# Scores of the second query tile as three rounded products, with queries made three units ahead

## The chip, the cores and the metric

The kernel runs on one core of one Trainium2 chip. The metric is device time in microseconds of one execution, 882.83 as the median of three runs (882.65 to 883.41).

## The reference, cut to what matters

A transformer block with modulated layer norms: B = 16 batches of S = 256 tokens, D = 256. The attention is a latent one, with 16 heads, query width 192 and a latent of 64:

```python
q = rmsnorm(h @ wq_a.T) @ wq_b.T            # 16 heads of 128 + 64 (rope)
kv = h @ wkv_a.T                            # 64 latent + 64 rope key
k_nope, v = split(rmsnorm(kv[..., :64]) @ wkv_b.T)
scores = einsum(qf, kf) * SCALE             # qf, kf: nope part and rope part
probs = softmax(where(causal, scores, min))
x = x + gate_a * (probs @ v @ wo.T)
...
x = x + gate_b * ffn(modulated_layernorm(x))   # every token of a batch of 256 is selected
```

All of it is float32. The weights of `wkv_b` are folded into those of `wq_b` and `wo` at the start, so that a head's query and key are both 64 latent and 64 rope elements, 128 in all, and all heads share one key.

## The kernel before

Each engine has its own instruction stream, written out by hand, with semaphores between them. There are three stages: projections and folded weights of all batches (to about 85 us), attention (to about 680 us) and the feed-forward part. Attention is a loop over batches (`Fori(1, B - 1)`, the first and last written out), and in each over NP = 8 units p; a unit is a pair of heads (j = 0, 1), and u = 8b + p counts units. The work of a unit:

- `queries` (L559): ten matmuls make the latent and rope rows of a later unit's queries in PSUM bank 0. A float32 product is made from rounded operands (dtype float32r) as high x high + low x high + high x low.
- `rotate` (VectorE, L921): the cosine product and a shuffle from bank 0. `latent_rows` (ScalarE, L1298): copies of the latent rows to `query`; `finish_rope` (GpSimd, L1540): the rope rows, three instructions.
- `scores` (TensorE, L578): for each head, the first query tile against the first 128 keys (near) and the second tile against all 256 keys (far), as plain float32 matmuls. Each appears as two records in the profile. Bank 1 + j holds them.
- `masked` (VectorE, L907): scale, causal mask and row minimum, two instructions for each head. `exps` (ScalarE, L1308): the exponentials with their sums. `invert` (VectorE, L939) and `normalise` (GpSimd, L1552).
- `turn_probs` (L593): six transposes, two units later; `keep_pt` copies them to SBUF, one head on VectorE (L931) and one on ScalarE (L1320).
- Once for four units: `weigh` (L603) multiplies the latents with the turned probabilities of four units, at p = 1 and 5; `round_o` (ScalarE) and `split_o` (VectorE, L946) split the result in high and low parts, one half at p = 2 and 6, one at p = 3 and 7; `project` (L621) multiplies them with the output weights, 12 matmuls at p = 2 and 6, six at p = 3, 7, 0 and 4.
- Once for a batch: `swap_key`, `round_q` (ScalarE), `split_q` (VectorE, L896) for the next batch, `gate` (VectorE, L950) and `add_out` (GpSimd, L1584) for the last one.

SP's queue loads the modulation rows: `load_h` and `load_g` (L389 to L393). `carry_wait` is a one-element memset of VectorE that carries a wait for the custom instruction behind it.

## Time and profile before

| | |
|---|---|
| median of three runs | 882.83 us |
| profiled execution | 883.48 us |
| its span | 881.7 us |
| granted TensorE clock over the span | 1.00 |
| busy in the span, PE / DVE / ACT / POOL | 858.1 / 630.6 / 621.0 / 690.7 us |

The span is the time from the first to the last recorded instruction; 1.8 us of the execution's own time lie around it. PE is TensorE's matmuls, PEld its weight loads, DVE VectorE, ACT ScalarE, POOL GpSimd. Matmuls are pipelined: the recorded duration of one is longer than the distance to the next, so its cost on TensorE is read from the distance between two starts. On VectorE and ScalarE an instruction's successor can also start a little before its recorded end.

### The profile page before, as it was taken

Reading aid. Unit: us, or ns where it says so; the run is one execution under the profiler, and the core shown is the slowest. Engines: PE = TensorE matmul, PEld = TensorE weight load, DVE = VectorE, ACT = ScalarE, POOL = GpSimd, SP = SyncE. Lnnn points to the kernel's source line nnn. Section 1 sums busy time; section 2 is a strip of 40 time slices with the busy share of each in tenths; the row PEclk is TensorE's granted clock in tenths of the full one; section 3 lists DMA queues with packets and bytes.
Section 4 is the critical chain, followed back from the end, with each engine's and each line's share of the span. In section 5 each row is a group of like instructions: output and inputs, shape, how many; then the busy total and the mean of one; then the engine's idle time right before and its main releaser. Section 6 shows DMA issues by size and latency. Waiting matters only on the chain.

```text
span 881.7 us, 23982 instructions
## 1 busy us (share of the span) xinstructions
PE 858.1 (97%) x6856; PEld 782.6 (89%) x6856; DVE 630.6 (72%) x2704; ACT 621.0 (70%) x2109; POOL 690.7 (78%) x890
## 2 busy tenths in 40 slices
PE   6999999999999999999999999999998999999997
PEld 4677789999899998999989999899987999999997
DVE  6887667676676766767667676676767787777875
ACT  3687778777777777777777777777766655566553
POOL 2888888888988889888898888988887276767663
PEclk9999999999999999999999999999999999999999
DMA  9801000000000000000000000000003012211111
GB/s 316 253 2 45 1 3 8 0 6 0 6 6 0 6 0 6 6 0 6 0 6 6 0 6 0 6 6 0 6 1 115 13 60 59 59 55 46 49 46 42
DMA packets 20159, 27.63 MB, mean 31 GB/s; under 512 B 2240, under 2 KB 16320, under 8 KB 19616
## 3 DMA queue, kind: packets, MB, share of 16 engines
q1 hardware_dynamic: 19040, 26.81, 9.6%
q10 hardware_dynamic: 1056, 0.41, 0.2%
q0 software_dynamic: 32, 0.03, 0.1%
q8 instruction: 14, 0.23, 0.1%
q14 instruction: 17, 0.14, 0.1%
HBM read 22.99 MB, written 4.26 MB: 31 GB/s over the span
## 4 chain that ended last, share of the span: by engine, by line
PE 88%; POOL 4%; DVE 4%; issue 1%; ACT 1%; ACTq 0%; POOLq 0%; DVEq 0%
PE bank L589 18%; PE bank L617 10%; PE bank L448 10%; PE bank L449 10%; PE bank L450 10%; PE bank L600 9%; PE bank L568 3%; PE bank L574 3%; PE bank L569 3%; PE bank L575 3%; PE bank L570 3%; PE bank L486 2%; POOL probs L1559 1%; PE bank L670 1%; POOL rms_r L1500 1%
## 5 line engine op out<-in xcount | busy, mean ns | idle before, releaser
L1559 POOL TENSOR_TENSOR probs<-probs,row_inv 128x256 f32<-128x256 f32 (+1 forms) x256 | 210.1, 842 | 30.2 <-DVE row_inv L944 22.3
L1316 ACT ACTIVATE probs<-scored,row_min 128x128 f32<-128x128 f32 (+1 forms) x512 | 226.1, 445 | 1.2
L1326 ACT ACTIVATE pt<-bank 128x384 f32<-128x384 f32 x128 | 63.1, 493 | 117.9 <-PE bank L600 117.9
L916 DVE CUSTOM_DVE_ANT_0 scored<-bank,mask_pad 128x128 f32<-128x128 f32 x256 | 73.4, 287 | 99.4 <-issue 88.8
L1547 POOL TENSOR_TENSOR query<-pe_rot,pe_cos 64x256 f32<-64x256 f32 x128 | 92.9, 726 | 31.9 <-ACT query L1306 26.6
L589 PE MATMUL bank<-key_t,query 128*128 (+2 forms) x512 | 108.6, 335 | 1.7 <-POOL query L1549 1.6
L918 DVE CUSTOM_DVE_ANT_0 scored<-bank,mask_pad 128x256 f32<-128x256 f32 x256 | 107.4, 420 | 0.0
L600 PE MATMUL bank<-ident,probs 128*128 128x128 f32 x768 | 105.7, 274 | 1.5 <-DVE pt L937 1.0
L600 PEld LDWEIGHTS bank<-ident,probs 128*128 128x128 f32 x768 | 90.2, 141 | 17.8 <-POOL probs L1559 5.9
L589 PE MATMUL bank<-key_sw,query 128*128 (+2 forms) x512 | 104.7, 327 | 0.0
L1549 POOL TENSOR_TENSOR query<-pe_rot,pe_cos 64x256 f32<-64x256 f32 x128 | 94.1, 735 | 10.1
L1544 POOL TENSOR_TENSOR pe_rot<-pe_rot,rope 128x256 f32<-128x256 f32 x128 | 94.1, 735 | 9.8 <-DVE pe_rot L929 7.2
L1316 ACT ACTIVATION_READ_ACCUMULATOR probs<-scored,row_min 128x1 f32 x512 | 96.8, 189 | 0.0
L617 PE MATMUL bank<-pt,lat_now 128*64 128x256 f32 (+1 forms) x1024 | 90.3, 329 | 0.0
L928 DVE TENSOR_TENSOR pe_cos<-bank,rope 128x256 f32<-128x256 f32 x128 | 54.4, 425 | 48.8 <-PE bank L575 34.5
L568 PE MATMUL bank<-q_hi,wq_hi 128*128 128x256 f32 x256 | 83.1, 324 | 1.7 <-ACT query L1306 1.7
L617 PEld LDWEIGHTS bank<-pt,lat_now 128*64 128x64 f32 x1024 | 64.1, 137 | 22.8
L589 PEld LDWEIGHTS bank<-key_sw,query 128*128 128x128 f32 x512 | 77.3, 191 | 6.6
L1048 DVE TENSOR_TENSOR act_lo<-act_full,act_hi 128x512 fp32r<-128x512 f32 x64 | 60.4, 946 | 22.0 <-ACT act_full L1440 21.6
L448 PE MATMUL bank<-wq_hl,act_hi 128*128 128x256 f32 x256 | 73.6, 288 | 2.6 <-DVE act_lo L1048 2.5
L589 PEld LDWEIGHTS bank<-key_t,query 128*128 128x128 f32 x512 | 67.5, 190 | 8.5 <-issue 5.3
L448 PE MATMUL bank<-wout_hi,o_hi 128*128 128x256 f32 x256 | 72.6, 284 | 1.6 <-DVE o_lo L948 1.6
(168 smaller groups left out, 2692.3 us busy)
## 6 DMA issues: line engine op xcount, KB each, us to landing
mod_h<-mod_rows SPq DMA_DIRECT2D x16, 256.0 KB, 3.5
out_x<-f_out SPq DMA_DIRECT2D x15, 256.0 KB, 2.2
x_sb<-in_L_attn_hidden_states SPq DMA_DIRECT2D x3, 1024.0 KB, 15.5
mod_g<-mod_rows SPq DMA_DIRECT2D x16, 128.0 KB, 2.9
gate_a<-mod_rows SPq DMA_DIRECT2D x16, 128.0 KB, 2.9
qn_t<-in_L_ffn_w SPq DMA_DIRECT2D x2, 1024.0 KB, 7.6
wqn_nat<-in_wqn_rows SPq DMA_DIRECT2D x1, 1536.0 KB, 14.5
wmod_late<-in_L_wmod SPq DMA_DIRECT2D x1, 1024.0 KB, 12.5
```

The source lines that it names most:

```text
L448: mm(out_ap, lh, rh, start=start, stop=False, **kw)
L449: mm(out_ap, ll, rh, start=False, stop=False, **kw)
L568: mm(dst[tile], wq_hi0[:, w[tile]], q_hi0[:, :], start=(tile == 0), stop=False, skip_group_check=True)
L589: last = mm(bank[1 + j][:, q0:q0 + n], query[:, p % 2, j * S + q0:j * S + q0 + P], key, start=(q0 == 0), stop=True, skip_group_check=True)
L600: last = nc.tensor.transpose(bank[3 + j][:, n * P:n * P + P], probs[:, p % 2, j, n * P:n * P + P], ident[:, :])
L617: last = mm(bank[5 + i // 2][64 * j:64 * j + 64, (i % 2) * S + S - n:(i % 2) * S + S], lat_now[:, k * KL:k * KL + KL], pt[:, i, j, c0:c0 + ...
L918: v.tensor_tensor_reduce(out=o[:, P:SCORE], in0=s[:, P:SCORE], in1=mask_pad[:, :], scale=-SCALE, scalar=3.0e38, op0=ALU.add, op1=ALU.min, ...
L1316: last = a(probs[:, p % 2, j, c], scored[:, p % 2, j, c], ACT.Exp, scale=-1.0, bias=row_min[:, p % 2, n:n + 1], accum_out=row_sum[:, p % 2 ...
L1544: g.tensor_tensor(pe_rot[:, p % 2, :], pe_rot[:, p % 2, :], rope[:, S:2 * S], ALU.mult).then_inc(pool_step, 1)
L1547: g.tensor_tensor(query[0:64, p % 2, S:2 * S], pe_rot[0:64, p % 2, :], pe_cos[0:64, p % 2, :], ALU.add).then_inc(pool_step, 1)
L1549: g.tensor_tensor(query[64:128, p % 2, 0:S], pe_rot[64:128, p % 2, :], pe_cos[64:128, p % 2, :], ALU.add).then_inc(a_query, 1)
L1559: last = g.tensor_tensor(part, part, inv[:, :, t:t + 1].broadcast_to([P, 2, n]), ALU.mult)
```

## The change

The far scores become three rounded products each. For this the keys of a batch are split once into `key_hi` and `key_lo`, and in each unit the second tile of the queries into `late_hi` (ScalarE, `round_late`) and `late_lo` (VectorE, `split_late`). The near scores stay plain. Queries are made three units ahead instead of two, in four `query` buffers instead of two, and the rope and latent rows are finished two units ahead instead of one. On TensorE the order in a unit becomes near scores, turn, far scores, `weigh`, `queries`, `project`; before it was scores, turn, `queries`, `weigh`, `project`. On VectorE `keep_pt` comes first, `split_o` stands between the two heads of `masked`, and `split_late` comes behind `rotate`; on ScalarE and GpSimd the order changes as shown. The fourth query buffer shares memory with the gate rows `mod_g`, so their first loads wait for the last scores.

```diff
-                load_g(slot, slot)
...
+            sp.wait_ge(a_score, 2 * NP * B)
+            for slot in range(2):
+                load_g(slot, slot)
...
-            def scores(b, p, first=False):
+            def near_scores(b, p, first=False):
...
                 pe.wait_ge(a_query, u + 1)
+                pe.wait_ge(a_latq, u + 1)
...
+                    key = (key_t[:, bass.ds(b * S, P)], key_sw[:, bass.ds((b % 2) * S, P)])[j]
+                    mm(bank[1 + j][:, 0:P], query[p % 4][:, j * S:j * S + P], key, start=True, stop=True, skip_group_check=True)
+
+            def far_scores(b, p):
+
+                u = NP * b + p
+                pe.wait_ge(a_late, u + 1)
+                if p == 0:
+                    pe.wait_ge(k_split, 2 * (b + 1))
+                for j in range(2):
+                    cols = bass.ds((b % 2) * 2 * S + j * S, S)
+                    last = three(bank[1 + j][:, P:SCORE], (late_hi[:, p % 2, j, :], late_lo[:, p % 2, j, :]),
+                                 (key_hi[:, cols], key_lo[:, cols]), False, True, skip_group_check=True)
                     last.then_inc(a_score, 1)
...
-                    scores(b, p, first and p == 0)
+                    near_scores(b, p, first and p == 0)
...
                         turn_probs(*before(b, p, 2))
-                    if p + 2 < NP:
-                        queries(b, p + 2)
-                    elif not last:
-                        queries(b + 1, p + 2 - NP)
+                    far_scores(b, p)
                     if p % 4 == 1 and (not first or p >= 5):
                         weigh(*group(b, p, 5))
+                    if p + 3 < NP:
+                        queries(b, p + 3)
+                    elif not last:
+                        queries(b + 1, p + 3 - NP)
...
+            def split_key(b, half):
+
+                dve.wait_ge(k_hi_done, 2 * b + half + 1)
+                src = (key_t[:, bass.ds(b * S, S)], key_sw[:, bass.ds((b % 2) * S, S)])[half]
+                cols = bass.ds((b % 2) * 2 * S + half * S, S)
+                v.tensor_tensor(key_lo[:, cols], src, key_hi[:, cols].bitcast(F32), ALU.subtract).then_inc(k_split, 1)
+
+            def split_late(b, p):
 
                 u = NP * b + p
-                if not isinstance(b, int) or u >= 2:
+                dve.wait_ge(a_late_hi, u + 1)
+                src = query[p % 4].rearrange("p (j n) -> p j n", j=2)[:, :, P:S]
+                v.tensor_tensor(late_lo[:, p % 2, :, :], src, late_hi[:, p % 2, :, :].bitcast(F32), ALU.subtract).then_inc(a_late, 1)
...
             def attention(b, first=False, last=False):
                 for p in range(NP):
-                    masked(b, p)
+                    if p == 5 and not last:
+                        split_q(b + 1, 0)
+                    if not first or p >= 2:
+                        keep_pt(*before(b, p, 2))
                     if first and p == 0:
                         keep_k(B - 1)
-                    if not first or p >= 1:
-                        invert(*before(b, p, 1))
-                    if p == 5 and not first:
-                        gate(b - 1, 1)
+                    masked(b, p, 0)
                     if p % 4 in (2, 3) and (not first or p >= 6):
                         split_o(*group(b, p, 4 + p % 4), p % 4 - 2)
-                    if not first or p >= 2:
-                        keep_pt(*before(b, p, 2))
-                    if p + 2 < NP:
-                        rotate(b, p + 2)
+                    masked(b, p, 1)
+                    if p % 4 == 1:
+                        if p == 5 and not last:
+                            split_q(b + 1, 1)
+                        invert(b, p)
+                    if p + 3 < NP:
+                        rotate(b, p + 3)
                     elif not last:
-                        rotate(b + 1, p + 2 - NP)
+                        rotate(b + 1, p + 3 - NP)
+                    if p + 1 < NP:
+                        split_late(b, p + 1)
+                    elif not last:
+                        split_late(b + 1, 0)
...
+                    if p in (4, 5) and not first:
+                        gate(b - 1, p - 4)
+                    if p in (1, 4) and not last:
+                        split_key(b + 1, p // 4)
+                    if p % 4 != 1:
+                        invert(b, p)
...
+            def round_late(b, p):
+
+                u = NP * b + p
+                act.wait_ge(a_query, u + 1)
+                act.wait_ge(a_latq, u + 1)
+                if not isinstance(b, int) or u >= 2:
+                    act.wait_ge(a_score, 2 * (u - 1))
+                src = query[p % 4].rearrange("p (j n) -> p j n", j=2)[:, :, P:S]
+                a(late_hi[:, p % 2, :, :], src, ACT.Copy).then_inc(a_late_hi, 1)
...
                     if p + 1 < NP:
-                        latent_rows(b, p + 1)
+                        round_late(b, p + 1)
...
-                pool.wait_ge(a_latq, u + 1)
-                g.tensor_tensor(query[0:64, p % 2, S:2 * S], pe_rot[0:64, p % 2, :], pe_cos[0:64, p % 2, :], ALU.add).then_inc(pool_step, 1)
+                if not isinstance(b, int) or u >= 4:
+                    pool.wait_ge(a_score, 2 * (u - 3))
+                g.tensor_tensor(query[p % 4][0:64, S:2 * S], pe_rot[0:64, p % 2, :], pe_cos[0:64, p % 2, :], ALU.add).then_inc(pool_step, 1)
...
             def attention(b, first=False, last=False):
                 for p in range(NP):
-                    if p + 1 < NP:
-                        finish_rope(b, p + 1)
-                    elif not last:
-                        finish_rope(b + 1, 0)
                     if not first or p >= 1:
                         normalise(b, p - 1) if p else normalise(b - 1, NP - 1)
+                    if p + 2 < NP:
+                        finish_rope(b, p + 2)
+                    elif not last:
+                        finish_rope(b + 1, p + 2 - NP)
```

On ScalarE a unit before was `latent_rows(p + 1)`, `round_o`, `keep_pt(p - 2)`, `exps` of both heads; after it is `latent_rows(p + 2)`, `round_late(p + 1)`, `round_o`, `keep_pt(p - 2)` (first at p = 1 and 5), `exps`. `round_key`, a rounding of 128x256 for each half of the next batch's keys, comes at the end of p = 1. Queries(0, 2) are made before the first scores.

## Rows read from the trace of the kernel before

**Rows 1.** The page's chain of work that ended last, shares by engine.

```profile
PE 88%; POOL 4%; DVE 4%; issue 1%; ACT 1%; ACTq 0%; POOLq 0%; DVEq 0%
```

**Rows 2.** Busy time by stretch, here attention without its start, with clock, DMA share and GB/s.

```profile
120.00:690.00 570.00, 565.89 (x4666) 516.79 (x4665) 391.86 (x1962) 433.56 (x1516) 483.70 (x625) 1.00 0.03 8
```

**Rows 3.** Timeline of TensorE: start, duration, line, operands, count; units 6 and 1.

```profile
407.02 0.92 PE L589 MATMUL bank<-key_t,query 128*128 x4
...
410.27 0.28 PE L448 MATMUL bank<-wout_hi,o_hi 128*128 128x256 f32 x1
...
419.44 0.82 PE L589 MATMUL bank<-key_t,query 128*128 x4
420.09 0.82 PE L589 MATMUL bank<-key_sw,query 128*128 x4
420.75 0.86 PE L600 MATMUL bank<-ident,probs 128*128 128x128 f32 x6
421.36 0.37 PE L568 MATMUL bank<-q_hi,wq_hi 128*128 128x256 f32 x1
421.56 0.28 PE L569 MATMUL bank<-q_hi,wq_lo 128*128 128x256 f32 x1
421.68 0.28 PE L570 MATMUL bank<-q_hi,wq_hl 128*128 128x256 f32 x1
...
422.71 2.82 PE L617 MATMUL bank<-pt,lat_now 128*64 128x256 f32 x32
425.46 0.49 PE L589 MATMUL bank<-key_t,query 128*128 x2
```

**Rows 4.** Groups by line and form, 120 to 690 us: busy us, mean ns.

```profile
L1282 ACT ACTIVATE q_hi<-qn_t 128x256 fp32r x14 | 5.8, 416 | 0.0
```

**Rows 5.** Timelines of TensorE (first row) and VectorE, end of unit 5.

```profile
404.06 0.28 PE L575 MATMUL bank<-q_lo,wq_hl 128*128 128x256 f32 x1
404.38 0.42 DVE L928 TENSOR_TENSOR pe_cos<-bank,rope 128x256 f32<-128x256 f32 x1 [0.34 <-PE bank L575]
...
405.07 0.41 DVE L900 TENSOR_TENSOR q_lo<-qn_t,q_hi 128x256 fp32r<-128x256 f32 x1
406.17 1.09 DVE L904 TENSOR_TENSOR q_lo<-qn_t,q_hi 64x128 fp32r<-64x128 f32 x2 [0.69 <-ACT q_hi L1286]
```

**Rows 6.** Timeline of GpSimd, units 5, 6, 0 and 1.

```profile
404.56 1.81 POOL L1559 TENSOR_TENSOR probs<-probs,row_inv 128x256 f32<-128x256 f32 x2
406.34 0.77 POOL L1544 TENSOR_TENSOR pe_rot<-pe_rot,rope 128x256 f32<-128x256 f32 x1
...
411.10 1.27 POOL L1587 TENSOR_TENSOR x_sb<-x_sb,gated 128x512 f32 x1
...
419.06 1.61 POOL L1559 TENSOR_TENSOR probs<-probs,row_inv 128x256 f32<-128x256 f32 x2 [0.18 <-POOL query L1549]
...
423.07 1.61 POOL L1559 TENSOR_TENSOR probs<-probs,row_inv 128x256 f32<-128x256 f32 x2
```

**Rows 7.** Timelines of VectorE and TensorE, unit 6 of the last batch.

```profile
668.17 0.66 DVE L948 TENSOR_TENSOR o_lo<-bank,o_hi 128x512 fp32r<-128x512 f32 x1
668.89 0.39 PE L448 MATMUL bank<-wout_hi,o_hi 128*128 128x256 f32 x1 [0.80 <-DVE o_lo L948]
```

**Rows 8.** Timeline of VectorE, units 6 and 7: split_o, keep_pt, masked of both heads.

```profile
409.30 0.66 DVE L948 TENSOR_TENSOR o_lo<-bank,o_hi 128x512 fp32r<-128x512 f32 x1
409.88 0.55 DVE L937 COPY pt<-bank 128x384 f32<-128x384 f32 x1
...
412.56 0.29 DVE L916 CUSTOM_DVE_ANT_0 scored<-bank,mask_pad 128x128 f32<-128x128 f32 x1 [1.20 <-issue]
...
413.22 0.29 DVE L916 CUSTOM_DVE_ANT_0 scored<-bank,mask_pad 128x128 f32<-128x128 f32 x1
```

**Rows 9.** Start of attention: first scores on TensorE, latent_rows(0, 1) on ScalarE.

```profile
86.50 0.92 PE L589 MATMUL bank<-key_t,query 128*128 128x128 f32 x4 [0.27 <-POOL query L1549]
...
87.81 0.38 ACT L1306 ACTIVATE query<-bank 64x256 f32<-64x256 f32 x1
```

More of the change, by code:

```diff
@@ L992, in attention @@
                         low_w(1)
-                    if p == 4 and not first:
-                        gate(b - 1, 0)
-                    if p == 5 and not last:
-                        split_q(b + 1, 0)
-                        split_q(b + 1, 1)
             def chain(b, n, ins):
@@ L1091, in _ @@
             rotate(0, 1)
+            for half in range(2):
+                split_key(0, half)
+            split_late(0, 0)
+            rotate(0, 2)
             base = step[0]
@@ L1410, in _ @@
                     swap_key(0, b - 7)
+                if b == B - 2:
+                    for half in range(2):
+                        round_key(0, half)
+            round_late(0, 0)
             keep_q(B - 2)
             keep_latent(0)
+            latent_rows(0, 1)
             attention(0, first=True)
```

89 lines of the change are left out of this document (63 added, 26 removed).

## The prediction

> **What bounds the kernel now.** I read the chain that ended last first, then the engines' busy time by stage, and then the timelines of all engines over one batch in the middle of attention. The chain runs over TensorE for 88% of the span [rows 1]. In the attention stretch alone it idles 4 us of 570, while GpSimd is busy 85%, ScalarE 76% and VectorE 69% [rows 2]. The reader should see in the TensorE timeline that a unit (one pair of heads, index p) has no gap: scores take 1.31 us, the six turns of the probabilities 0.61, the ten query matmuls 1.35, the latents' product 2.75, and the next scores follow [rows 3]. Four units last from 407.02 to 425.46, 18.44 us; a batch is 36.9, sixteen batches 590. So a microsecond less on TensorE counts fully, unless another engine is then late, and every new wait of TensorE counts as well.
>
> **What the change saves.** One head's scores of 128 + 256 columns take 0.65 us (419.44 to 420.09) [rows 3]. By columns the near tile is 0.22 and the far tile 0.43 or 0.44, so far tiles cost 0.87 us a unit. Rounded matmuls of 128x256 start 0.12 us apart [rows 3], so six of them cost 0.71. The first rounded matmul behind plain ones takes 0.20, not 0.12; that extra 0.08 moves from the queries to the far scores. In the long units (p = 1 and 5) the weigh step has such a change of kind on both sides before and after, so no more is paid. Saved: 0.16 us x 128 units = 20.5 us. With nothing late, a batch would be 35.6 us.
>
> **What it adds to other engines.** ScalarE gets `round_late` in each unit and two `round_key` in each batch. The nearest row is a rounding of 128x256 at 0.42 us [rows 4]: 4.2 us a batch on 28.0 (76% of 36.9) is 32.2 of 35.6, so it fits. VectorE gets ten subtractions of 128x256 a batch (`split_late` x8, `split_key` x2). The nearest row is L900 with 0.41 us [rows 5]: 4.1 on 25.4 is 29.5, which fits too. From above these are bounded by the second half of `split_q` part 1, which is smaller and yet took some 0.73 us (below). GpSimd's arithmetic is unchanged. One round of normalise and rope work takes 4.01 us (419.06 to 423.07) and `add_out` 1.27 [rows 6]: 33.4 us a batch. Throughput is enough everywhere; what remains is order.
>
> **The wait for `a_late`.** In a long unit the queries now come behind weigh and are the last thing on TensorE. VectorE's queue holds `rotate(p+3)`, which needs them, and behind it `split_late(p+1)`, which the next unit's far scores need. Count from the end of the queries' slot. VectorE starts 0.20 us later (the last L575 starts at 404.06, its slot ends at 404.18, pe_cos starts at 404.38) [rows 5]. pe_cos and the shuffle take 0.69 to the next start (405.07) [rows 5], and the subtraction 0.41: it ends at 1.30. TensorE starts 0.06 after VectorE's end (668.17 + 0.66 = 668.83 against 668.89) [rows 7], at 1.36. Near scores and turns fill only 0.44 + 0.61 = 1.05. TensorE waits 0.31 us in units 2 and 6 of each batch, 31 times (the last batch has no queries at p = 5): 9.6 us. In the other units `project` or 0.7 us of it lies in between, and `split_late` is in time by 0.4 or more.
>
> **The wait for `a_olo`.** Behind `split_late(2)` VectorE has `split_key`, `keep_pt`, `masked` of head 0, and only then `split_o`, for which `project` in the same unit waits. From the same zero: 0.20 + 0.69, subtraction 0.34 to the next start, `split_key` 0.34, `keep_pt` 0.55, `masked` 0.66, `split_o` 0.66 to its end [rows 5, 7, 8]. That is 3.44, and TensorE starts at 3.50. It arrives there at 0.31 + 0.44 + 0.61 + 0.79 + 1.18 = 3.33. That is 0.17, and a restart costs 0.10 (four matmuls behind a wait take 0.92 us, without one 0.82) [rows 3, 9]. In unit 6 `gate`, of the same 128x256, stands for `split_key`, with the same result. Before, `split_o` was over at 409.96 and the first project matmul ran at 410.27 [rows 3, 8]: 0.3 us of cover, which the 0.5 to 0.7 us of new VectorE work use up. 0.27 x 30 = 8.1 us.
>
> **VectorE against GpSimd.** The new subtractions read both inputs from SBUF; `masked`, `keep_pt`, `rotate` and `split_o` read at least one from PSUM. The trace has such subtractions in unit 5 only, and both sides pay there: normalise takes 1.81 us instead of 1.61 when L900 falls into it [rows 5, 6]. The two L904 (64x128, so each alone at most L900's 0.41, and by size about 0.35) together take 1.09 us: the second stands while GpSimd's L1544 of 406.34 runs [rows 5, 6]. So a hit costs VectorE up to 0.38 us and GpSimd 0.20. The same pattern comes at the seam of units 1 and 2: `split_late(2)` starts, the rotation releases L1544 on GpSimd, and `split_key` comes behind it. That is 0.38 more on the way to `split_o`, x14 = 5.3 us. At unit 6, normalise(5) runs when `split_late(6)` comes; I take 0.2 us x15 = 3.0 (bounds 0 and 0.6). In unit 3 `split_o` is just in time; I take 0.1 us a batch, 1.6 us (bounds 0 and 0.4). The Trainium skill, page "SBUF — State Buffer", section "Who interferes with whom", states that a VectorE instruction with two SBUF inputs contends with a GpSimd instruction that reads SBUF and that the later one fully blocks until the first is over; the rows agree in direction, and GpSimd's 0.20 us for a 0.41 us instruction is less than a full block. By that rule taken whole the sum would be the third rival's, below.
>
> **The edges.** Queries(0, 2) move ahead of the first scores. They wait for latent_rows(0, 1), which ended at 88.2, so near scores start near 89.5 instead of 86.5 [rows 9], with 1.2 us of queries done ahead: about +1.5 us. At the end, the last `invert` comes ahead of `normed2(1)` and two `low_w`, up to 1.6 us earlier; but the last turn waits for `keep_pt` behind further `low_w`, so I give -1. In the last batch the units without queries wait 0.80 us for o_lo already (668.89) [rows 7]; there the saving is lost, +0.5. The two loads of mod_g now wait for the last scores on SP's queue, and `next_h(0)` is behind them; the first user of the latter comes behind the last normalise, a row scaling and a shift on GpSimd, the users of the former behind the whole first feed-forward block. I cost them at nothing; if that cover is gone, 1 to 2 us. The four query buffers and the lag of three cost nothing themselves; they replace the wait for `a_latq` on GpSimd, which is not on the path.
>
> **Sum.** -20.5 + 9.6 + 8.1 + 5.3 + 3.0 + 1.6 + 1.5 - 1 + 0.5 = +8.1 us. The profiled execution took 883.5 us (span 881.7), so 891.6; the median of the runs is 0.65 lower, 891.
>
> **Rivals.**
> - *Only the first wait is real (faster).* VectorE has `split_o` done by 3.33 us and its subtractions meet GpSimd in gaps. Then the sum is -20.5 + 9.6 + 1 = -9.9: 873. It needs VectorE to be 0.2 us quicker between rotation and `split_o`. It turns into a gain as soon as all waits of a half batch sum to under 0.6 us; the exact amount of VectorE's queue decides it, and 0.31 + 0.27 = 0.58 is right at that point. For it: VectorE stands idle for 178 us of the 570 [rows 2], so there is room between its instructions. With the `a_late` wait hidden too it is 862, the floor.
> - *Gain and waits cancel.* No collisions, both waits as computed: -20.5 + 9.6 + 8.1 + 1 = -1.8 to +1: 881 to 884.
> - *GpSimd becomes the bound.* Each of the ten new subtractions holds GpSimd for its whole 0.41 us: 33.4 + 4.1 = 37.5 a batch, and with half a microsecond of waits for `invert` and rotation 38.0 against 36.9: +1.1 x 16 = +18: 901; with twice these waits 909. Against it: the hit in the rows costs 0.20.
>
> **Numbers.** Forecast (slower) 0.43, its own range 886 to 898; only the first wait 0.34; cancel 0.11; GpSimd 0.12. A measurement of this kernel can tell about 0.2% (1.8 us) from no change. Slower 0.43 + 0.12 + 0.02 = 0.57, within 0.08, faster 0.35. For 8 in 10 the range must take in most of the fast case and part of GpSimd's: 868 to 905.
>
> **What the profile would show.** A far-score group of six rounded matmuls of 0.12 us, a gap of some 0.3 us ahead of it in units 2 and 6 released by late_lo, a second gap ahead of L448's successor released by o_lo, and normalise at 1.8 us in most units. A period of eight units near 37.4 us means I am right; 36.2 or less means the collisions and the o_lo wait were imagined. The forecast fails if VectorE's instructions run closer together than in unit 5, or if GpSimd is in its own waits when they come.

## The result and the profile after

The changed kernel takes 922.38 us (median of four runs, 920.69 to 922.54) against 882.81 for the kernel before beside it: ratio 1.0443, 95% interval 1.0425 to 1.0461. It is slower by 39.6 us, where 8 were forecast. Its profiled execution has a span of 920.2 us.

The page's chain of work that ended last, shares by engine, and the busy time of attention without its start (columns: stretch, its length, busy PE, PEld, DVE, ACT, POOL with counts, clock, DMA share, GB/s):

```profile
PE 78%; DVE 10%; issue 4%; ACT 2%; POOL 2%; DMA 1%; DVEq 0%; ACTq 0%; SPq 0%; POOLq 0%
```

```profile
120.00:690.00 570.00, 541.48 (x4716) 503.27 (x4716) 464.34 (x2059) 483.71 (x1616) 473.77 (x605) 1.00 0.01 3
```

Against [rows 1, 2] TensorE's share of the chain falls from 88% to 78% and VectorE's rises from 4% to 10%. TensorE now idles 28.5 us of 570, where it idled 4. GpSimd is less busy than before (473.8 against 483.7 us), so it hasn't become the bound.

The weigh step comes twice in a batch, and its starts cut attention into stages that can be compared. The table is worked out from them, in us of the profiled executions:

| | span start to first weigh | 15 batches, each | last two weighs apart | last weigh to the end |
|---|---|---|---|---|
| before | 109.4 | 36.91 | 19.0 | 199.6 |
| after | 112.3 | 38.72 | 27.5 | 199.6 |
| d1 | 112.3 | 36.45 | 22.5 | 199.6 |
| d2 | 111.9 | 36.46 | 20.2 | 199.6 |

Of the 38.5 us more of span, 27.0 are in the loop, 2.9 at the start and 8.6 at the end of attention. The feed-forward part is the same. Some 1.5 us of the start and 1.9 of the end are a lower clock of TensorE (last section).

The seam of units 1 and 2 on TensorE, where [rows 3] showed no gap (start, duration, line, operands, count, and in brackets the idle time before it with its releaser):

```profile
441.59 2.82 PE L646 MATMUL bank<-pt,lat_now 128*64 128x256 f32 x32
444.35 0.39 PE L587 MATMUL bank<-q_hi,wq_hi 128*128 128x256 f32 x1
...
445.63 0.38 PE L608 MATMUL bank<-key_t,query_n 128*128 x2
445.85 0.39 PE L608 MATMUL bank<-key_sw,query_n 128*128 x2
446.07 0.82 PE L629 MATMUL bank<-ident,probs 128*128 128x128 f32 x6
447.96 0.39 PE L467 MATMUL bank<-key_hi,late_hi 128*128 x1 [1.07 <-DVE late_lo L950]
448.18 0.28 PE L468 MATMUL bank<-key_hi,late_lo 128*128 x1
...
448.78 0.28 PE L587 MATMUL bank<-q_hi,wq_hi 128*128 128x256 f32 x1
...
450.47 0.39 PE L467 MATMUL bank<-wout_hi,o_hi 128*128 128x256 f32 x1 [0.35 <-DVE o_lo L992]
```

The six rounded far scores take 0.82 us (447.96 to 448.78), as computed. Ahead of them TensorE waits 1.07 us for `late_lo`, and ahead of `project` 0.35 for `o_lo`. The view of TensorE's waits for 120 to 660 us puts all of its waits in a line each (us in total, times, longest):

```profile
PE bank L467 <- DVE late_lo L950: 22.6, 27, 1.1
PE bank L467 <- DVE o_lo L992: 5.0, 14, 0.4
```

These waits are counted from the modelled end of the matmul before, so they come out too small. The weight load ahead of the far scores waits longer:

```profile
PEld bank L467 <- DVE late_lo L950: 29.0, 27, 1.3
```

From start to start, the turns in front of these scores take 1.88 us in unit 2 and 1.46 in unit 6, for 0.57 elsewhere. So the wait for `late_lo` costs 1.31 and 0.89 us, 2.2 us a batch.

The same seam on VectorE, to be laid beside [rows 5, 8], and on GpSimd, beside [rows 6]:

```profile
445.92 0.42 DVE L972 TENSOR_TENSOR pe_cos<-bank,rope 128x256 f32<-128x256 f32 x1 [0.80 <-PE bank L594]
...
446.61 1.29 DVE L950 TENSOR_TENSOR late_lo<-query_n,late_hi 128x256 fp32r<-128x256 f32 x1
447.83 0.96 DVE L943 TENSOR_TENSOR key_lo<-key_t,key_hi  x1
448.70 0.55 DVE L981 COPY pt<-bank 128x384 f32<-128x384 f32 x1
...
449.74 0.68 DVE L992 TENSOR_TENSOR o_lo<-bank,o_hi 128x512 fp32r<-128x512 f32 x1
```

```profile
446.01 1.61 POOL L1654 TENSOR_TENSOR probs<-probs,row_inv 128x256 f32<-128x256 f32 x2
447.58 0.92 POOL L1638 TENSOR_TENSOR pe_rot<-pe_rot,rope 128x256 f32<-128x256 f32 x1
```

The first of these rows holds two instructions. The second of the two by itself:

```profile
446.58 1.04 POOL L1654 TENSOR_TENSOR probs<-probs,row_inv 128x512 f32<-128x512 f32 x1
```

This is the main reading of the trace. `late_lo` is a subtraction of 128x256 that takes 0.41 us when GpSimd is quiet (451.58 in the next unit). Here it starts at 446.61, just behind the start of GpSimd's instruction of 446.58 to 447.62, and ends at 447.90, 0.28 us behind that instruction's end. `key_lo` behind it starts in GpSimd's next instruction, which ends at 448.50, and ends at 448.78, again 0.28 behind. That instruction of GpSimd takes 0.92 us where 0.73 is its undisturbed length. The two together cost VectorE 1.4 us more than their 0.82.

This is the rule of the whole stretch. Of its 118 `late_lo`, 93 start while an instruction of GpSimd runs. In 79 of these more than 0.1 us of it is left, and 74 of the 79 end 0.28 us behind its end. The other five start within 0.02 us of GpSimd's, and ten more just ahead of it. These 15 take their 0.41 us, and GpSimd's instruction 1.0 instead of 0.73. The groups (line, operands, count, busy us, mean ns):

```profile
L950 DVE TENSOR_TENSOR late_lo<-query_n,late_hi 128x256 fp32r<-128x256 f32 x88 | 58.5, 665 | 0.0
L943 DVE TENSOR_TENSOR key_lo<-key_t,key_hi x14 | 13.4, 959 | 0.0
```

ScalarE's part at the same seam: `round_o` comes behind the latent rows of unit 4's queries, which wait for the rotation, and so the way to `o_lo` starts at 447.98.

```profile
446.75 0.38 ACT L1382 ACTIVATE query_n<-bank 64x256 f32<-64x256 f32 x1 [1.23 <-DVE pe_rot L973]
447.14 0.38 ACT L1383 ACTIVATE query_n<-bank 64x256 f32<-64x256 f32 x1
447.54 0.42 ACT L1373 ACTIVATE late_hi<-query 128x256 fp32r<-128x256 f32 x1
447.98 0.60 ACT L1418 ACTIVATE o_hi<-bank 128x512 fp32r<-128x512 f32 x1
```

The end of attention, in the order of VectorE, SP's queue, ScalarE and TensorE:

```profile
696.32 1.13 DVE L950 TENSOR_TENSOR late_lo<-query_n,late_hi 128x256 fp32r<-128x256 f32 x1
698.79 0.41 DVE L1000 TENSOR_TENSOR gated<-bank,gate_a 128x256 f32<-128x256 f32 x1
```

```profile
699.37 0.33 SPq L416 DMA_DIRECT2D gate_a<-mod_rows  x1
699.97 0.40 SPq L422 DMA_DIRECT2D qn_t<-in_L_ffn_w  x1
```

```profile
705.81 1.15 ACT L1475 ACTIVATE wq_hi<-qn_t 128x512 fp32r<-128x512 f32 x2 [2.78 <-DMA qn_t<-in_L_ffn_w]
```

```profile
701.49 0.39 PE L467 MATMUL bank<-wout_hi,o_hi 128*128 128x256 f32 x1 [2.69 <-DVE o_lo L992]
...
708.22 0.39 PE L467 MATMUL bank<-wout_hi,o_hi 128*128 128x256 f32 x1 [3.23 <-DVE o_lo L992]
...
714.23 0.58 PE L467 MATMUL bank<-h_hi,wq_hi 128*128 128x256 f32 x1 [3.23 <-DVE h_lo L1094]
```

The second half of `gate(14)` now comes behind `late_lo` and the variance of unit 5. SP's queue loads the next `gate_a` only behind it, and the first feed-forward weights behind that. ScalarE waits 2.78 us for those weights with `round_o` of unit 7 queued behind it. TensorE waits 9.2 us at three places where before it waited 2.7 (two of 0.80 for `o_lo`, one of 1.08 for `h_lo`).

### The profile page after: what moved, and what is told of

The parts are those of the page before. It is cut to its first block, busy times and chain, and to the rows that moved or that the text cites. A ratio compares the mean times of both kernels' runs of the same rounds, so it can differ in the third digit from the quotient of the medians.

```text
span 920.2 us, 25441 instructions
## 1 busy us (share of the span) xinstructions
PE 859.1 (93%) x7112; PEld 793.1 (86%) x7112; DVE 730.2 (79%) x2864; ACT 693.4 (75%) x2269; POOL 700.3 (76%) x890
## 4 chain that ended last, share of the span: by engine, by line
PE 78%; DVE 10%; issue 4%; ACT 2%; POOL 2%; DMA 1%; DVEq 0%; ACTq 0%; SPq 0%; POOLq 0%
PE bank L467 14%; PE bank L468 12%; PE bank L469 12%; PE bank L646 9%; PE bank L629 7%; PE bank L608 5%; PE bank L587 3%; PE bank L593 3%; PE bank L594 3%; PE bank L589 3%; PE bank L588 3%; PE bank L505 2%; DVE late_lo L950 2%; DVE key_lo L943 1%; DVE o_lo L992 1%
## 5 line engine op out<-in xcount | busy, mean ns | idle before, releaser
L1654 POOL TENSOR_TENSOR probs<-probs,row_inv 128x256 f32<-128x256 f32 (+1 forms) x256 | 207.3, 830 | 75.6 <-DVE row_inv L988 62.7
L467 PE MATMUL bank<-key_hi,late_hi 128*128 (+1 forms) x256 | 83.4, 326 | 27.1 <-DVE late_lo L950 26.8
L1638 POOL TENSOR_TENSOR pe_rot<-pe_rot,rope 128x256 f32<-128x256 f32 x128 | 100.0, 781 | 1.4 <-DVE pe_rot L973 1.3
L981 DVE COPY pt<-bank 128x384 f32<-128x384 f32 x128 | 70.6, 551 | 27.0 <-PE bank L629 26.0
L467 PE MATMUL bank<-wout_hi,o_hi 128*128 128x256 f32 x256 | 77.6, 303 | 11.1 <-DVE o_lo L992 11.0
L1644 POOL TENSOR_TENSOR query_n<-pe_rot,pe_cos 64x256 f32<-64x256 f32 x96 | 75.4, 785 | 7.5
L1642 POOL TENSOR_TENSOR query_n<-pe_rot,pe_cos 64x256 f32<-64x256 f32 x96 | 71.4, 744 | 12.3 <-POOL pe_rot L1638 4.6
L587 PE MATMUL bank<-q_hi,wq_hi 128*128 128x256 f32 x256 | 75.8, 296 | 3.4 <-ACT query_n L1383 3.2
L467 PEld LDWEIGHTS bank<-key_hi,late_hi 128*128 128x128 f32 x256 | 48.3, 189 | 35.5 <-DVE late_lo L950 35.5
L1099 DVE TENSOR_TENSOR act_lo<-act_full,act_hi 128x512 fp32r<-128x512 f32 x64 | 60.6, 948 | 21.7 <-ACT act_full L1534 21.4
L467 PE MATMUL bank<-h_hi,wq_hi 128*128 128x256 f32 x256 | 73.7, 288 | 3.2 <-DVE h_lo L1094 3.2
L468 PE MATMUL bank<-h_hi,wq_lo 128*128 128x256 f32 x256 | 73.3, 286 | 0.0
## 6 DMA issues: line engine op xcount, KB each, us to landing
wmod_late<-in_L_wmod SPq DMA_DIRECT2D x1, 1024.0 KB, 12.8
```

The source lines that it names most:

```text
L467: mm(out_ap, lh, rh, start=start, stop=False, **kw)
L468: mm(out_ap, ll, rh, start=False, stop=False, **kw)
L587: mm(dst[tile], wq_hi0[:, w[tile]], q_hi0[:, :], start=(tile == 0), stop=False, skip_group_check=True)
L1638: g.tensor_tensor(pe_rot[:, p % 2, :], pe_rot[:, p % 2, :], rope[:, S:2 * S], ALU.mult).then_inc(pool_step, 1)
L1644: g.tensor_tensor(query[p % 4][64:128, 0:S], pe_rot[64:128, p % 2, :], pe_cos[64:128, p % 2, :], ALU.add).then_inc(a_query, 1)
L1654: last = g.tensor_tensor(part, part, inv[:, :, t:t + 1].broadcast_to([P, 2, n]), ALU.mult)
```

## The experiments

All times are medians; ratios are to the kernel before, run beside, with a 95% interval. The kernel before took 882.7 to 883.3 us beside all of them. "After" is the changed kernel. The edits named e, c, d and f start from it, those named b from the kernel before.

### What the second SBUF input costs

**e1**: after, with an instruction of one SBUF input in place of the two kinds of new subtraction.

```diff
-                v.tensor_tensor(late_lo[:, p % 2, :, :], src, late_hi[:, p % 2, :, :].bitcast(F32), ALU.subtract).then_inc(a_late, 1)
...
+                    last = v.bn_stats(bn_junk[:, 0, :], query[p % 4][:, P:P + S])
```

The stand-in begins with the third unit, for the keys with the third batch; from there on the low parts are not computed.

> The changed kernel with the subtractions of split_late and split_key (from unit 2 and batch 2 on) replaced by a batch-norm statistics instruction of the same 256 elements, which reads one SBUF tensor and writes six values; so late_lo and key_lo keep their first contents. All waits and the order stay. Theory L (the collision of two-input instructions with GpSimd carries most of the loss): the instruction in late_lo's place takes 0.41 us in all units, the waits for it shrink from 0.6 and 1.1 us to about 0.3, the o_lo wait to under 0.3, a batch from 38.8 to about 37.0 us: 892 to 898. Theory O (the place in the queue, behind a rotation that waits for the last queries, carries it): the collisions are a small part, a batch stays above 38 us: 910 to 920.

Measured 900.73 us, ratio 1.0200 (1.0183 to 1.0217): 21.7 us less than after, with 37.60 us a batch. TensorE's wait ahead of the far scores falls from 22.6 us in 27 to 5.3 in 28. Of these 21.7 us, 16.8 are in the loop, where the change had lost 27.0. The rest is not all the second input's: at the start e1 has no stretch at the lower clock, and its attention begins 1.2 us earlier. So more than half of the loop's loss hangs on the second input; 18 us of the whole are left.

**b1** and **b2**: an extra instruction in each unit of the kernel before, behind `rotate`, which nothing waits for.

```diff
+                    v.tensor_tensor(junk[:, p % 2, :], mask_pad[:, :], rope[:, 0:S], ALU.subtract)   # b1
+                    v.bn_stats(junk[:, p % 2, 0:6], rope[:, 0:S])                                    # b2
```

> The kernel before the change with one more subtraction of 128x256 in each unit on VectorE, behind rotate; it reads two constant SBUF tensors and nothing waits for it. Theory L: the instruction takes 0.6 to 0.7 us in the mean instead of 0.41, with the longest over 1.2, and GpSimd's instructions grow by 0.1 to 0.2 us a unit; the time rises by 0 to 15 us, since VectorE and GpSimd have room but their results come later. Without a collision: 0.41 us everywhere, and the time as before, 883.

> The same place and the same 256 elements as the run before, but a batch-norm statistics instruction with one SBUF input. Both theories: 0.41 us in every unit, GpSimd unchanged; the time rises by no more than VectorE's 0.35 us a unit in front of masked costs, 883 to 886. Its difference to the run before is the price of the second SBUF input.

b1 takes 890.13 us, 1.0080 (1.0063 to 1.0097), b2 883.04, 1.0002 (0.9992 to 1.0011). An instruction of VectorE of the same size is free with one SBUF input and costs 7.1 us with two. The two groups, b1's first:

```profile
L984 DVE TENSOR_TENSOR junk<-mask_pad,rope 128x256 f32<-128x256 f32 x121 | 81.2, 671 | 0.0
```

```profile
L984 DVE BATCH_NORM_STATS2 junk<-rope 128x6 f32<-128x256 f32 x121 | 49.9, 413 | 0.0
```

Alone both take 0.41 us at the shortest. With one input the longest of 121 is 0.42, with two it is 1.40. GpSimd pays less: from b2 to b1 its long normalisation (128x512) goes from a mean of 1.04 to 1.12 us, its rope product from 0.75 to 0.81. Of the 7.1 us, 5.5 are in the loop; TensorE waits there for the normalised probabilities, 2.3 us in 13 from 120 to 660 us.

The stand-in also writes less, 6 values instead of 256. That this isn't the cause is shown by an instruction of the changed kernel that writes the same 128x256 into SBUF, but reads one of its inputs from PSUM. It is never over 0.43 us, though 88 of the 118 start while GpSimd runs:

```profile
L972 DVE TENSOR_TENSOR pe_cos<-bank,rope 128x256 f32<-128x256 f32 x118 | 49.7, 421 | 29.3 <-PE bank L594 28.4 <-POOL query L1644 0.8
```

### What the order of the queues costs

**e2**: on VectorE `split_late(p + 1)` ahead of `rotate(p + 3)`.

```diff
+                    split_late(b, p + 1)
                     rotate(b, p + 3)
-                    split_late(b, p + 1)
```

> The changed kernel with split_late(p+1) ahead of rotate(p+3) on VectorE. Theory O: the waits for late_lo of 0.6 and 1.1 us a batch vanish, since the subtraction runs while weigh and the queries run; rotate is late by at most 0.4 us, which nothing waits for: 895 to 905. Theory L: the subtraction still meets GpSimd in most units, and what it loses now delays rotate and split_o instead: 912 to 922.

914.75 us, 1.0360 (1.0343 to 1.0377). The waits for `late_lo` are gone from the view of waits, but those for `o_lo` are now 12.2 us in 35 where they were 5.0 in 14: of 22.6 us only 7.6 came out. A wait that is removed uncovers the next one on the same way. The six executions of e2 lie between 909.5 and 915.2 us, and the trace is that of the fastest, so differences to e2 are uncertain by some 5 us.

**e5**: e1 and e2 together.

> The two edits of the first and second kernel together: one-input instructions, and split_late's place ahead of rotate. Both theories: no wait for late_lo; the o_lo wait under 0.3 us. If both causes are real and add up, the loop comes to its TensorE work, 35.7 to 36.3 us a batch: 872 to 884. If the order alone were the cause, this is equal to the second kernel; if the collision alone, equal to the first.

902.32 us, 1.0210 (1.0192 to 1.0227), the same as e1. With the stretch gone the place of `split_late` doesn't matter, so what is left of e1's loss lies elsewhere in the order.

**e6**: e2, and on ScalarE at p = 2 and 6 `round_o` of the first half ahead of `latent_rows`. **e7**: e6, and `gate(b - 1, 1)` right behind `masked` of unit 5.

```diff
+                    if p % 4 == 2 and (not first or p >= 6):
+                        round_o(*group(b, p, 6), 0)
                     latent_rows(b, p + 2)
                     round_late(b, p + 1)
...
                     masked(b, p, 1)
+                    if p == 5 and not first:
+                        gate(b - 1, 1)                                   # e7
```

> The changed kernel with split_late ahead of rotate, and on ScalarE round_o of the first half ahead of latent_rows(p+2) in units 2 and 6. Theory Q (what is left of the loss is a chain of queues: the rotation of a long unit's queries releases latent_rows, behind which round_late and round_o wait, then split_o, then project): both o_lo waits of 0.5 us a batch go, and 38.1 us a batch become 37.2 or less: 898 to 903. Rival (the o_lo wait is VectorE's own queue, keep_pt and masked ahead of split_o, stretched by GpSimd): under 0.3 us a batch, 910 to 915.

> As the run before, and gate(b-1, 1) behind masked of unit 5, where it was before the change. Tail theory: in the last batch SP's load of the first feed-forward weights waits for this gate, and ScalarE for the load, and this is most of the 6 to 8 us by which the last two latents' products stand further apart than before the change: that distance comes down from about 25.2 to 19 to 21 us, the time is 4 to 6 us under the run before. Rival: the load is not on the path, and the time is within 1 us of it.

e6 takes 898.01 us, 1.0169 (1.0152 to 1.0185), e7 895.46, 1.0144 (1.0127 to 1.0161). `round_o` needs only weigh, which is over 1.3 us before the queries are; behind `latent_rows` it waits for the rotation of these queries as well. That was worth 16.7 us between the medians, and 12.0 in the loop of the two traces (38.08 to 37.28 us a batch). The gate took the last two weighs from 25.97 to 22.95 us apart and little else, 2.5 us in all.

**e3**: after, with the queries ahead of weigh again on TensorE, as before.

```diff
+                    queries(b, p + 3)
                     weigh(*group(b, p, 5))
-                    queries(b, p + 3)
```

> The changed kernel with weigh behind queries again, as it was before the change. Theory O: the rotation can start 2.75 us earlier against the next unit, so late_lo is never waited for: 895 to 905; split_o gets its input 1.2 us later, so the o_lo wait may grow to some 0.5 us in four units a batch. Theory L: GpSimd and VectorE meet as often as before: 915 to 925.

955.47 us, 1.0824 (1.0805 to 1.0842). My expectation was badly wrong. TensorE now waits 23.4 us in 26 for ScalarE's latent rows and 12.8 in 13 for `q_lo`; ScalarE's `round_o` waits for the later weigh with everything queued behind it. The clock has a part too: it is at the lower level for a stretch in 13 of the 15 batches, and these take 40.9 to 42.1 us but for the last one, the two without it 39.6 and 39.7. With the other orders as they are in this kernel, a lag of three goes better with weigh first.

**o1**: the new order alone. The far scores are plain, at the same place behind the turn. Queries and keys are not rounded or subtracted for them, nor waited for.

```diff
-                    last = three(bank[1 + j][:, P:SCORE], (late_hi[:, p % 2, j, :], late_lo[:, p % 2, j, :]),
-                                 (key_hi[:, cols], key_lo[:, cols]), False, True, skip_group_check=True)
+                    last = mm(bank[1 + j][:, P:SCORE], query[p % 4][:, j * S + P:j * S + S], key, start=False, stop=True, skip_group_check=True)
```

> The changed kernel with plain far scores: the new order, the four query buffers and the lag of three are kept, and the far scores are plain float32 matmuls at the same place behind the turn; late_hi, late_lo, key_hi and key_lo are not made. Theory: the new order alone costs only its edges, +1.5 to +3 us at the start and up to 3 at the end, and what a batch lost it lost through the new instructions: 36.9 us a batch, 884 to 889 in all. Rival 'the order by itself is bad' (queries last in the long unit, so that rotation, latent rows and round_o are late for the next unit): waits for o_lo or query stay in units 2 and 6 and the batch takes 37.5 or more, 893 to 900.

897.24 us, 1.0167 (1.0152 to 1.0183): the rival. The new order costs 14 us with none of the new instructions: 8.7 in the loop (37.49 us a batch), and 4.6 between the last two weighs (23.5). No wait over 0.2 us is in its loop. The view of TensorE shows the 0.58 us of a batch as slots that are each a little longer: a long unit takes 6.08 us for 5.99 before, the unit behind it 4.80 and 4.91 for 4.68. In that unit `project` takes 1.53 us for 1.42, which is the 0.1 of a restart: it still waits for `o_lo`, too shortly for the view. The first weigh is at 108.8, earlier than before (109.4).

**c1**: e7 with e1's one-input instruction.

> e7 with the one-input stand-in for the subtractions of the late queries and the keys (bn_stats of 256 elements, from the third unit and the third batch on; the low parts are then not computed). e7 took 895.5 us. Theory 'two independent causes' (the order of the queues, which e6 and e7 mended, and the second SBUF input, which stretches late_lo while GpSimd works): what is left over the 883 of before is mostly the second input, so 882 to 888, with the o_lo wait of unit 2 or 6 gone. Rival 'one cause' (the stretched subtractions only hurt through the order of the queues, already mended): 892 to 896, as e7.

879.77 us, 0.9965 (0.9953 to 0.9977), 36.32 us a batch. With the order mended, the second input is worth 15.7 us, 14.5 of them in the loop (37.29 to 36.32 us a batch), and without it the idea of the change gives a gain. One cause isn't enough: e7 alone is at 895, e1 alone at 901.

### Which instruction it is

**d1**: e7 with the first half of `split_key` at p = 3. **f1**: the same on after, with nothing else. **f2**: on e2.

```diff
-                    if p in (1, 4) and not last:
-                        split_key(b + 1, p // 4)
+                    if p in (3, 4) and not last:
+                        split_key(b + 1, p - 3)
```

> e7 (895.5 us), with the first half of split_key at p = 3 in place of p = 1. At p = 1 it stands ahead of keep_pt, masked and split_o of unit 2, and key_lo took 1.10 us there while GpSimd normalised (the other half, at p = 4, 0.75). Theory: o_lo then comes 0.7 to 1.1 us earlier in unit 2 and the only wait of TensorE that is left in a batch (0.38 us and 0.1 for the restart, 14 times, 5.1 us of waiting) is gone: -6 to -8 us, 887 to 889. Rival: the subtraction now meets normalise at p = 3 and pushes what is behind it by as much, same as e7.

> The changed kernel with the first half of split_key at p = 3 in place of p = 1 and nothing else. Theory: key_lo (0.96 us in unit 2) no longer stands ahead of split_o, whose wait was 0.35 us a batch and 0.1 for the restart; the two waits for late_lo (1.07 and 0.64 us) come from the subtraction of the queries behind the rotation and stay: 6 to 12 us less than the change, 910 to 916. Rival: key_lo was the common cause of what followed (as in e7, where it was worth 12 us though the wait shown was 5): 900 to 908.

> e2 (914.75 us: split_late ahead of rotate) with the first half of split_key at p = 3. Theory: the rest of the way to o_lo (rotation, latent rows, round_late, round_o, split_o) is as in e2 and keeps a wait in units 2 and 6: e2 less 8 to 12, 903 to 907. Rival: with key_lo away the order of round_o no longer matters: 886 to 892.

d1 takes 883.25 us, 0.9994 (0.9986 to 1.0003); f1 916.55, 1.0380 (1.0363 to 1.0396); f2 903.83, 1.0238 (1.0222 to 1.0255). One subtraction a batch, moved by two units, gives 12.2 us in e7, 10.9 in e2 and 5.8 in after, where the two waits for `late_lo` stay as they were (22.6 us in 28). The 10.9 are from e2's median, which is uncertain as said above. The two groups of d1 and the same one of e7 last:

```profile
L950 DVE TENSOR_TENSOR late_lo<-query_n,late_hi 128x256 fp32r<-128x256 f32 x90 | 53.6, 596 | 0.3 <-ACT late_hi L1375 0.3
L943 DVE TENSOR_TENSOR key_lo<-key_t,key_hi x14 | 5.7, 404 | 0.0
```

```profile
L943 DVE TENSOR_TENSOR key_lo<-key_t,key_hi x14 | 15.2, 1087 | 0.0
```

At p = 3 `key_lo` meets no work of GpSimd and takes 0.40 us; at p = 1 in e7 it took 1.09 each time, on the way to `split_o`. The gain is more than the wait shown (5.1 us in 14). From the starts of the near scores on TensorE, unit 2 takes 5.21 us in e7 (432.90 to 438.11) and 4.57 in d1 (426.01 to 430.58), unit 0 4.05 in e7 (422.91 to 426.96) and 3.80 in d1 (452.63 to 456.43); unit 7 3.93 and 3.85, and the others agree within 0.03. That is the 0.84 us of a batch, to within the error of such a count: 0.64 where `key_lo` stood, of which 0.38 is the wait shown and the rest restarts and waits too short for the view, and 0.33 in units 7 and 0. In unit 0 of e7 the queries are held for some 0.2 us by ScalarE's latent rows, which d1 doesn't show; why the rows are late there I can't say.

### Fewer rounded products

**c3**: e7 with plain far scores, beside the near ones, at p = 2 and 6, and no rounding or subtraction for these. **c4**: also at p = 7 of the last batch. **d3**: d2 (below) with the same as c3.

```diff
+def plain(p, last=False):
+    return p in (2, 6)
...
-                    far_scores(b, p)
+                    if not plain(p, last):
+                        far_scores(b, p)
```

> e7, but in the units behind weigh (p = 2 and 6) the far scores stay plain float32 matmuls and stand with the near ones, so that the late queries of these units need no rounding, no subtraction and no wait; six of eight units have three rounded products. Theory: these two units hold the waits of a batch and the subtractions that fall into normalise, and both go with them. TensorE then needs 35.9 + 2 x 0.16 = 36.2 us a batch against 36.9 before: -10 us in the loop, +3 at the start, +2 to 4 at the end: 875 to 880, faster than before. Rival: the remaining subtractions with two SBUF inputs hold split_o and masked up as before: 886 to 893.

> c3 with plain far scores in the last unit (p = 7) of the last batch too, where ScalarE waited 2.9 us for GpSimd's rope rows of unit 7 before it could turn to the copies and exponentials of unit 6. Theory: the end of attention gets 1 to 3 us shorter, the rest is as c3. Rival: the end is set by the loads and splits of the feed-forward weights: same as c3.

> d2 with plain far scores in units 2 and 6, as c3 has them. In c3 the only waits of a batch were 0.33 and 0.24 us for o_lo, each with a restart of TensorE, and key_lo took 1.01 us ahead of the first. Theory (fewer subtractions with two SBUF inputs, and key_lo out of the way): the wait in unit 2 goes, that in unit 6 stays, so 37.57 - 0.45 = 37.1 us a batch, no better than d2 since the two plain units also lose their saving: 888 to 892. Rival: both waits go and the batch is 36.4: 879 to 882, faster than before.

c3 takes 898.43 us, 1.0175 (1.0161 to 1.0188), c4 897.85, 1.0173 (1.0160 to 1.0187), d3 896.28, 1.0150 (1.0136 to 1.0165). I forecast 875 to 880 for c3. In all three TensorE waits for `o_lo` 28 times, 7.7 us in d3 even with `key_lo` gone from the way, and the batch stays at 37.6. The runs exclude that the count of subtractions sets the time, since two fewer in each batch made d2 slower by 17 us. The trace of d3 shows what came in their place. The plain far scores stand ahead of the turn, and `keep_pt`, which is first in VectorE's queue, needs the turn (unit 2, rows of TensorE and VectorE in order of time):

```profile
396.58 0.82 PE L622 MATMUL bank<-key_sw,query_n 128*128 x4
397.24 0.82 PE L645 MATMUL bank<-ident,probs 128*128 128x128 f32 x6
397.86 0.56 DVE L998 COPY pt<-bank 128x384 f32<-128x384 f32 x1 [0.84 <-PE bank L645]
399.64 0.39 PE L480 MATMUL bank<-wout_hi,o_hi 128*128 128x256 f32 x1 [0.31 <-DVE o_lo L1009]
```

The unit begins at 395.93, so the turn starts 1.31 us into it and `keep_pt` 1.93. In d2 these are 0.44 and 1.06, with no wait in front of `keep_pt`. `masked`, `split_o` and `project` follow later, and units 2 and 6 take 5.24 and 5.23 us for d2's 4.56 and 4.74: 1.2 us a batch, about the whole difference. No run moves the turn alone.

### The end of attention

**d2**: d1, with `normed2(1)` moved from ahead of the weights' and h's split to between the last two `keep_pt`. **b3**: the same edit in the kernel before.

```diff
                     if last and p == NP - 1:
-                        normed2(1)
                         low_w(0)
                         low_w(1)
...
             keep_pt(B - 1, NP - 2)
+            normed2(1)
             keep_pt(B - 1, NP - 1)
```

> d1, and in the last unit VectorE splits the first feed-forward weights and h ahead of normed2(1), which comes between the last two keep_pt. In e7 and in c1 TensorE waits 3.24 us for h_lo, behind normed2(1) at 1.74 us and the weights' split at 1.81. Theory: 1.5 to 2 us less than d1, 885.5 to 887.5. Rival: normed2 is late for the second block of the feed-forward part, same as d1.

> The kernel before with d2's edit at the end of attention: the first feed-forward weights and h are split ahead of normed2(1), which comes between the last two keep_pt. TensorE waits 1.08 us for h_lo there (3.24 in d1, where the edit gave 3.7 us). Theory: the edit gives at most 1.3 us here, 881.5 to 883, and d2 stays ahead of it by its loop. Rival: it gives the same 3.7 us, 879.5, and d2 is no better than it.

d2 takes 879.55 us, 0.9958 (0.9945 to 0.9971), and b3 882.53, 0.9994 (0.9984 to 1.0003). d2 is the version that computes everything and beats both kernels: 0.4% under before, 4.6% under the change as it was made. In d2's trace TensorE's wait for `h_lo` is 1.21 us, in d1's 3.24. The edit gives 3.7 us between the medians, but d1's executions lie in two groups (881.1 to 881.6 and 883.2 to 884.5), and the traces show 2.3 us of it at the end. Since the edit alone gives the kernel before nothing that can be told from no change, d2's lead comes from its loop (36.46 against 36.91 us a batch, 6.7 us of 15 batches), less 2.5 at the start and 1.2 at the end.

## Why the prediction was wrong

The sign was right and the size was not; the forecast of 891 missed by 31 us, and its range by 17.

**The saving** held in its sum, in part by luck. A batch of d1 without its short waits is 5.94 + 4.41 + 3.71 + 3.71 us for half of it, and twice that is 35.5; 35.6 was predicted. A short unit saves the 0.16 us that were computed (3.87 to 3.71), a long one only 0.05 (5.99 to 5.94). The prediction said that no more is paid there for changes of kind, but before the change weigh had plain scores behind it, and now it has rounded matmuls on both sides. This costs 0.2 us a batch, 3 us in all. The kernel before had as much in units 2 and 6, where its scores took 1.41 us instead of 1.31, and the 35.5 leave such losses out. The restart after a wait costs TensorE 0.1, as the prediction took it.

**The wait for `a_late`** was counted as 0.31 us at 31 places, 9.6 us. The view shows 22.6 us at 27 places of the loop, 1.07 in unit 2 and 0.64 in unit 6. From start to start, as the prediction counts, it is 1.31 and 0.89, some 33 us in 15 batches. The count from the queries' end was right to 0.1 up to the start of `late_lo` (0.29 + 0.69 for 0.20 + 0.69); the term that failed is the 0.41 for the subtraction, which is 1.29 there. The prediction had seen that `split_late(2)` stands next to GpSimd's work, but it placed the hit behind it, on `split_key`, with 0.38.

**The wait for `a_olo`** was 8.1 us for 30 places. It shows 5.0 us at 14, with 0.1 for each restart 6.4, and from start to start 0.62 in unit 2, some 9 us in 15 batches. The size is near by luck: the prediction had the wait in unit 6 as well and 0.38 more for `key_lo`, and e2 shows that it was capped by the wait in front: without that one it is 12.2 at 35.

**VectorE against GpSimd** is the step that failed. It gave the collisions 0.38, 0.2 and 0.1 us, 9.9 us in all, from a hit on an instruction of half the length, and only 3.0 of it where `split_late` itself is hit, in unit 6. The runs show a subtraction that ends 0.28 us behind GpSimd's instruction where that one started first, up to 1.3 us for 0.41, and this in most of its places: 0.67 on the mean of 118. e1 puts this at 21.7 us in the changed kernel (16.8 in the loop), c1 at 15.7 in the mended one (14.5), b1 against b2 at 7.1 for eight such instructions a batch in the kernel before. Here the rule of the Trainium skill (page "SBUF — State Buffer", section "Who interferes with whom", the later one fully blocks until the first is over) fits the trace: 74 of 79 `late_lo` end 0.28 us behind GpSimd's instruction. The prediction weighed it and set it aside because GpSimd's share in one row was 0.20 of 0.41. That row shows the other side of the pair: there L900 started at 405.07, and GpSimd's second normalising instruction behind it, at 405.13. GpSimd's 0.92 for 0.73 in the trace after is the same 0.2. So GpSimd, where it comes second, loses 0.2 to 0.3 us of the 0.41 that a full block would cost, and VectorE all but 0.13 us of what is left of GpSimd's instruction.

**The third rival** read the same rule as GpSimd being held, and got 901 to 909. The time was nearer to it than to the forecast, but its mechanism isn't the one: GpSimd is less busy than before, and VectorE, which mostly comes second, is the one that stands.

**The order of the queues** was walked through for two waits only. o1 shows that the order alone, with none of the new work, costs 14 us, which the sum has at 1.0 for the edges. e6 names one place: `round_o` behind `latent_rows`, that is behind the rotation of the queries. The prediction's way to `split_o` went over VectorE and left ScalarE out. This is a second failed step, a cost put at nothing, and the rivals had no place for it either.

**The edges.** +1.5 was expected at the start and 2.9 came. Some 1.5 us of these are the clock, which the prediction has no term for. In unit 0 after and e1 still run the same instructions; it takes 3.84 us in after, with the clock at the lower level from 88.7 to 92.1 us, and 3.12 in e1, at the upper level. What is left is near the 1.5, but only in part for the reason given. From the last wait that before and o1 share (84.2 and 83.1) to the first weigh o1, which also makes queries(0, 2) first, takes 0.5 us more than before, so the rest comes with the new instructions. At the end -0.5 was expected and +8.6 came, by the gate, SP's queue and the weights, with 1.9 of it by the clock. Against after, e6 has 1.6 us of that back, e7 3.0 more, d1 0.5 and d2 2.3; the 0.5 of d1 is the clock again, as its waits there are e7's. That the loads of mod_g cost nothing was right: from the last weigh to the end the kernel before takes 199.7 us and after 199.6.

**The first rival** (873, floor 862) needed waits of under 0.6 us in each half batch. Even c1, with no wait over 0.2 us in its loop, is at 879.8: the loop's short waits (0.8 us a batch over 35.5) stay, and 4.7 us more than before between the last two weighs, part of it the lower clock.

What stays open: how o1's 14 us divide among its single moves, and what decides whether the clock falls. For d3's waits the trace names the late turn, and no run tests it. Reading one of the subtraction's inputs from PSUM, which would take the second SBUF input away for good, wasn't tried.

## What to carry to other kernels

Before a VectorE instruction with two SBUF inputs goes on the way to something that TensorE needs, lay it against GpSimd's timeline at that very moment, and price it with what is left of GpSimd's instruction there (here plus 0.28 us), not with its own length. If the VectorE instruction comes first, GpSimd pays, here 0.2 to 0.3 us. Follow the new order along every engine's queue: an instruction that waits for a late producer (here `latent_rows`) holds those behind it whose own inputs are long there (here `round_o`). And mend such a change step by step: e2's move uncovered the next wait on the way, and only the moves of e2, e6, e7, d1 and d2 together turned 40 us of loss into 3 of gain.

## What the hardware showed

TensorE's clock was not the same in all of these runs, and I had not counted with a change of it at all. Columns as above, of the changed kernel; before, the clock over the span was 1.00:

```profile
714.00:721.00 7.00, 6.77 (x34) 6.56 (x36) 4.42 (x8) 2.52 (x5) 2.43 (x3) 0.56 0.10 37
88.20:92.00 3.80, 3.79 (x20) 3.79 (x20) 1.99 (x5) 0.76 (x2) 2.32 (x4) 0.56 0.02 4
```

The granted clock is 0.50, the lower level (1.2 of 2.4 GHz), from 88.7 to 92.1 us and from 713.3 to 720.1, and 1.00 around these stretches. The rounded matmuls behind 714.23 start 0.21 us apart instead of 0.12. The first stretch follows a wait of 2.02 us, the second one waits of 2.69, 3.23 and 3.23.

The waits alone don't decide it. Every kernel with the new order waits 2.0 us at the first place, and the clock falls behind it in after, d1, d2, e2, e6, e7, f1 and f2, but not in o1, e1, e3, e5, c1, c3, c4 and d3. At the end e7 waits 1.75, 1.14 and 3.23 us and d1 1.75, 1.13 and 3.24, and only e7's clock falls. No run shows what decides.

What it costs can be read where the work is alike. From the wait at the first place to the first weigh, d1 takes 24.2 us at the lower clock and d3, whose waits on the way are as long, 22.7: some 1.5 us. From the first matmul of h to the last weigh, after takes 6.4 us and d1 4.5: 1.9 us.
